# Score matmuls for the row maxima issued in pairs, in every second slot

## The chip, the cores and the metric

One core of a Trainium2 (trn2) chip runs the whole program. The metric is the device time of one execution in microseconds (us); the median of a few executions is compared. Engines: PE is TensorE, DVE is VectorE, ACT is ScalarE, POOL is GpSimd, SP issues most of the DMAs.

## What is computed

A cross-attention layer and a gated feed-forward layer, both with a residual, in float32. There are 4 batches of 1024 rows of 256 channels (`x`), and a context of 154 tokens a batch. 16 heads of 16 channels each; queries and keys are layer-normed per head.

```python
x = x + xattn(layernorm(x), ctx)     # q, k, v = x@Wq.T, ctx@Wk.T, ctx@Wv.T; q = ln(q)*SCALE; k = ln(k)
                                     # softmax(q @ k.T) @ v @ Wp.T + bp, 16 heads of 16
x = x + ffn(layernorm(x))            # sigmoid(xr @ W_r.T) * (relu(xk @ W_k.T)**2 @ W_v.T)
                                     # xr, xk: x mixed with the row before it, by mu_r, mu_k
```

The softmax needs the largest score of each row and head before the exponential. The kernel therefore computes the scores twice: once to find the maxima, and once, with the maxima already subtracted by two extra rows of the operands, for the exponential.

## The kernel before

The 4096 rows are cut into 8 blocks of 512 rows (`BLOCKS`); two blocks share a batch and so its keys. After a prologue that loads and splits weights and keys, a round `t` runs for each block, and a tail finishes the last blocks. The rounds are a software pipeline written out by hand, once per engine: in round `t`, PE does the attention of block `t`, the query projection and the maxima of block `t+1` (`n1`), the x transposes and queries of block `t+2` (`n2`), the output projection of block `t-1` (`p1`) and the feed-forward of blocks `t-2` and `t-3` (`p2`, `p3`). Every engine runs its own list strictly in order, and semaphores tie the lists together.

**Attends.** `attend(t, n, n)` (L421) is one score matmul into one of two PSUM banks `ps_a`, and `exponentials` (L719) on ACT reads it. There are 20 in a round (16 for the heads over the first 128 context tokens, 4 for the rest). Attend `n` waits until exponential `n-2` has been computed. After each five exponentials `weigh_values` (L446) multiplies by the values into `ps_o` (2 + 8 matmuls), and `values_transposed`, after ACT's copy of `ps_o`, transposes the result for DVE's `divide` (L971). PE's list (`one_round`, L505) puts other work between the attends, so that PE need not wait for ACT.

**Scores for the maxima.** For a block there are two key chunks `kc` of 128 channels (8 heads), and for each 10 units `u`. `score_unit(t, kc, u)` (L391) for `u` below 8 is one matmul (L401): 64 rows of `qh` (4 heads) against the masked keys `kmh` of those heads, 512 columns. An even unit takes operand rows 0 to 63 and writes bank 0 of `ps_b` (L168), an odd one takes rows 64 to 127 and writes bank 1. Units 8 and 9 hold the 26 remaining tokens (4 matmuls of 104 columns each, L406). A unit waits until DVE has read the maxima of the unit before the last, which used the same bank (`b_read`). DVE's `maxima` (L951) reduces a unit as soon as it is there; `join_maxima` (L964) joins both parts after unit 9, `maxima_transposed` (L415) on PE transposes the result through bank 0 of `ps_b`, `maxima_copy` (L713) on ACT copies it to `ct`, and SP places it in the operands of the attends. Unit 0 of the next chunk waits for that copy (`ct_copied`), as it writes the same bank.

**Where the units stand before.** In round `t`: `kc` 1 of block `t`, units 4 to 7, one behind each of attends 0 to 3, then 8 and 9 together behind attend 4; `kc` 0 of block `t+1`, units 0 and 1 together behind the value product that follows attend 6, then unit 2 ahead of attend 8, units 3 to 7 one to a slot up to attend 13, and 8 and 9 together behind attend 13; `kc` 1 of block `t+1`, units 0 to 3, one each behind attends 16, 17, 18 and 19.

**Other engines around it.** DVE's list (`one_round`, L1027) names the maxima in the same order and puts other work between them: in the first half `gate_values` (L1025), `divide`, `join_maxima`, the casts of `qh` (L949) and the first `mix` (L1013); then for block `t+1` maximum 2, `divide`, the second `mix`, maxima 3 and 4, `residual` (L994), maxima 5 and 6, `residual`, `x2_statistics` (L1003), maximum 7, `divide`, 8 and 9. At the round's end come `square_sums_q`, maxima 0 to 3 of `kc` 1 and `deviations` (L921, ten short operations), whose result POOL's `normalise_queries` (L1189) turns into the normed queries that `q_transposed` (L362, behind attend 3) transposes. ACT's list (L770) puts between the exponentials the copies of `ps_o`, the query copies `q_copy` (L675), and the `ffn_tanh` (L764). The feed-forward and projections share three PSUM banks `ps_w`; `free` (L325) makes PE wait until a bank's last reader is done. So `queries` (L356) behind attend 17 waits for the tanh of the gates.

Of the kernel before, what the change touches and what calls it, by code (L numbers as in the profile page):

```python
# [20 lines left out]
BLOCKS = B * N // T  # L21
# [32 lines left out]
def wait(eng, sem, value):  # L54
    if value > 0:
        eng.wait_ge(sem, value)
# [14 lines left out]
def xattn_ffn(nc, x, context, weights, aux, out):  # L71
# [3 lines left out]
    with ExitStack() as stack:  # L75
# [131 lines left out]
        def unit(t, kc, u):  # L207

            return 2 * UNITS * t + UNITS * kc + u
# [111 lines left out]
        def _(pe):  # L321
# [69 lines left out]
            def score_unit(t, kc, u):  # L391

                buf, q = t // 2 % 2, u % 2
                rows_ = slice(QUAD * q, QUAD * q + QUAD)
                if u == 0:
                    pe.wait_ge(qh_ready, KC * t + kc + 1)
                    pe.wait_ge(masked, KC * (t // 2) + kc + 1)
                    wait(pe, ct_copied, 2 * t + kc)
                wait(pe, b_read, unit(t, kc, u) - 1)
                if u < 2 * J:  # L400
                    pe.matmul(ps_b[:, q, :].rearrange("p (i m) -> p i m", i=4),  # L401
                              qh[rows_, kc, P * (u // 2):P * (u // 2) + P], kmh[rows_, buf, kc, :, 0:M0],
                              start=True, stop=True).then_inc(b_ready, 1)
                else:
                    for j in range(J):
                        last = pe.matmul(ps_b[:, q, 4 * M1 * j:4 * M1 * (j + 1)].rearrange("p (i m) -> p i m", i=4),  # L406
                                         qh[rows_, kc, P * j:P * j + P], kmh[rows_, buf, kc, :, M0:M],
                                         start=True, stop=True)
                    last.then_inc(b_ready, 1)

            def score_units(t, kc, first, last):
                for u in range(first, last + 1):
                    score_unit(t, kc, u)
# [7 lines left out]
            def attend(t, first, last):  # L421
                par, buf = t % 2, t // 2 % 2
                for n in range(first, last + 1):
                    gr, k = n // 5, n % 5
                    if n == 0:
                        pe.wait_ge(const_placed, t // 2 % 2 + 1)
                    if k in (0, 2):
                        r = 2 * (gr % 2) + k // 2
                        pe.wait_ge(stacked[r], 16 * 3 * (t + 1))
                        pe.wait_ge(keys_stacked[r], 16 * 3 * (t // 2 + 1))  # L430
                    if k == 0 and gr % 2 == 0:
                        for j in range(2):
                            pe.wait_ge(max_placed[j], 16 * (2 * t + gr // 2 + 1))
                    wait(pe, e_ready, EXPS * t + n - 1)
                    if k < 4:
                        h = 4 * gr + k
                        done = pe.matmul(ps_a[:, n % 2, :], kb[0:ROWS, buf, h // 2, h % 2, 0:M0],  # L437
                                         xq[0:ROWS, par, h // 2, :], start=True, stop=True)
                    else:
                        pe.wait_ge(kr_placed, t // 2 + 1)  # L440
                        for g in (2 * gr, 2 * gr + 1):
                            done = pe.matmul(ps_a[:, n % 2, :], kr[0:ROWS, buf, g, :], xq[0:ROWS, par, g, :],  # L442
                                             start=(g == 2 * gr), stop=(g == 2 * gr + 1))
                    done.then_inc(a_ready, 1)
# [33 lines left out]
            def x2_transposed(t, hf, bank):  # L478
                free(bank)
                pe.wait_ge(xn2_ready, 2 * (t + 1))  # L480
                transpose_tiles(xn, hf, bank, x2t_ready)
                reader[bank] = [(x2t_copied, 2 * t + hf + 1)]
# [16 lines left out]
            def ffn_values(t, hf, bank):  # L499
                free(bank)  # L500
                pe.wait_ge(kact_split, t + 1)
                project_parts(kah, kal, wv_high, wv_low, hf, bank, kv2_ready)
                reader[bank] = [(gated, 2 * t + hf + 1)]

            def one_round(t):  # L505

                n1, n2, p1, p2, p3 = t + 1, t + 2, t - 1, t - 2, t - 3

                attend(t, 0, 0)
                score_unit(t, 1, 4)  # L510
                if p3 >= 0:
                    ffn_values(p3, 0, 0)
                attend(t, 1, 1)
                score_unit(t, 1, 5)
                if p1 >= 0:
                    weigh_values(p1, 3)
                attend(t, 2, 2)
                score_unit(t, 1, 6)
                if p2 >= 0:
                    x2_transposed(p2, 0, 1)  # L520
                    x2_transposed(p2, 1, 2)
                attend(t, 3, 3)
                score_unit(t, 1, 7)
                if n1 < BLOCKS:
                    q_transposed(n1, 0, 0)
                    q_transposed(n1, 1, 1)
                if p1 >= 0:
                    values_transposed(p1, 3)
                attend(t, 4, 4)
                score_units(t, 1, 8, 9)  # L530
                if p3 >= 0:
                    ffn_values(p3, 1, 2)
                attend(t, 5, 5)
                if p1 >= 0:
                    o_transposed(p1, 0, 0)
                    o_transposed(p1, 1, 1)
                maxima_transposed(t, 1)
                attend(t, 6, 6)
                weigh_values(t, 0)
                if n1 < BLOCKS:  # L540
                    score_units(n1, 0, 0, 1)
                attend(t, 7, 7)
                if p2 >= 0:
                    ffn_keys(p2, 0, 2)
                if n1 < BLOCKS:
                    score_unit(n1, 0, 2)
                attend(t, 8, 8)
                values_transposed(t, 0)
                if t == 0:
                    for b, bank in ((1, 2), (2, 0), (3, 1)):  # L550
                        keys_transposed(b, bank)
                if p2 >= 0:
                    ffn_keys(p2, 1, 0)
                if n1 < BLOCKS:
                    score_unit(n1, 0, 3)
                attend(t, 9, 9)
                if p1 >= 0:
                    out_projection(p1, 0, 1)
                if n1 < BLOCKS:
                    score_unit(n1, 0, 4)  # L560
                attend(t, 10, 10)
                if p1 >= 0:
                    out_projection(p1, 1, 2)
                if n1 < BLOCKS:
                    score_unit(n1, 0, 5)
                attend(t, 11, 11)
                weigh_values(t, 1)
                if n1 < BLOCKS:
                    score_unit(n1, 0, 6)
                attend(t, 12, 12)  # L570
                if n2 < BLOCKS:
                    x1_transposed(n2, 0, 0)
                    x1_transposed(n2, 1, 1)
                if n1 < BLOCKS:
                    score_unit(n1, 0, 7)
                attend(t, 13, 13)
                values_transposed(t, 1)
                if n1 < BLOCKS:
                    score_units(n1, 0, 8, 9)
                if p2 >= 0:  # L580
                    ffn_gate(p2, 0, 2)
                attend(t, 14, 14)
                if p2 >= 0:
                    ffn_gate(p2, 1, 0)
                attend(t, 15, 15)
                if n1 < BLOCKS:
                    maxima_transposed(n1, 0)
                if n2 < BLOCKS:
                    queries(n2, 0, 1)
                attend(t, 16, 16)  # L590
                if n1 < BLOCKS:
                    score_unit(n1, 1, 0)
                weigh_values(t, 2)
                attend(t, 17, 17)
                if n1 < BLOCKS:
                    score_unit(n1, 1, 1)
                if n2 < BLOCKS:
                    queries(n2, 1, 2)
                attend(t, 18, 18)
                values_transposed(t, 2)  # L600
                if n1 < BLOCKS:
                    score_unit(n1, 1, 2)
                attend(t, 19, 19)
                if n1 < BLOCKS:
                    score_unit(n1, 1, 3)

            pe.wait_ge(aux_in, 16)
            for hf in range(2):
# [31 lines left out]
            for t in range(BLOCKS):  # L640
                one_round(t)
# [752 lines left out]
```

## Time and profile before

| | |
|---|---|
| runs (3) | 519.68, 522.36, 533.34 us; median 522.36 |
| profiled execution | 517.85 us, span 516.0 us, granted PE clock 0.92 |
| rounds | the first attend of rounds 0 to 7 starts at 51.86, 95.47, 142.04, 197.58, 251.75, 308.78, 367.39 and 420.89 us |
| the last round's attends end | about 458 us; the rest is the tail |

A timeline line gives start, duration, engine, line of the kernel, operation, output <- input, shape and count; in square brackets stands the time that the engine was idle before it and what ended that. Matmuls are pipelined, so their ends are modelled and the start of the next one is the better measure. Waits are put down to what came last.

### The profile page before, as it was taken

The page shows a single profiled execution, that of the slowest core. Times are in us where ns is not written, and L with a number is a line of the kernel's source. Part 1 is how long each engine was busy: PE and PEld are TensorE (multiplying, and loading weights), DVE is VectorE, ACT ScalarE, POOL GpSimd, SP SyncE. Part 2 cuts the span into 40 slices and gives each one's busy share as a digit, 9 for nine tenths or more (in the row PEclk, how much of TensorE's full clock was granted, in tenths as well). Part 3 has the DMA queues.
Part 4 walks back from the last instruction along what each step waited for, and adds up shares of the span by engine and source line. Part 5 has one row for each costly group of instructions (what it writes and reads, how often), then busy time and mean ns, then how long its engine had stood idle before and what let it go on. Part 6 is the DMA issues. An engine that isn't in the chain of part 4 may idle for free.

```text
span 516.0 us, 6192 instructions
## 1 busy us (share of the span) xinstructions
PE 430.8 (83%) x1954; PEld 259.9 (50%) x1954; DVE 302.8 (59%) x626; ACT 219.9 (43%) x399; POOL 180.0 (35%) x197
## 2 busy tenths in 40 slices
PE   3876997987898979898889979898889889985665
PEld 3443534454544645465555645556555535653434
DVE  5596645657259666755558835864656546413654
ACT  3533343554335444544444353543444255450402
POOL 3042333123017253506138503605232613353521
PEclk9987588999869999999899897998899899998989
DMA  8136060424102412151106120250006101101011
GB/s 283 47 74 165 1 152 15 114 44 123 42 1 61 105 57 60 40 125 43 42 0 166 41 69 7 73 128 8 1 0 166 41 3 35 49 1 41 1 41 41
DMA packets 23887, 32.29 MB, mean 63 GB/s; under 512 B 2992, under 2 KB 16176, under 8 KB 23856
## 3 DMA queue, kind: packets, MB, share of 16 engines
q1 hardware_dynamic: 21488, 26.40, 20.1%
q0 software_dynamic: 1008, 3.67, 2.1%
q10 hardware_dynamic: 1360, 1.84, 1.1%
q8 instruction: 16, 0.26, 0.2%
q14 instruction: 15, 0.12, 0.1%
HBM read 11.07 MB, written 4.19 MB: 30 GB/s over the span
## 4 chain that ended last, share of the span: by engine, by line
PE 60%; DVE 12%; issue 11%; ACT 7%; POOL 4%; SPq 3%; DMA 2%; ACTq 0%; DVEq 0%; POOLq 0%
PE ps_w L337 10%; PE ps_b L401 6%; PE ps_a L437 6%; PE ps_w L488 6%; PE ps_o L455 6%; PE ps_o L452 5%; PE ps_w L331 4%; PE ps_w L345 4%; PE ps_w L346 3%; PE ps_w L347 3%; PE ps_a L442 2%; DVE st L1007 2%; PE ps_o L463 2%; DVE nmax L956 1%; DVE ka L1019 1%
## 5 line engine op out<-in xcount | busy, mean ns | idle before, releaser
L727 ACT ACTIVATE e<-ps_a 128x512 f32<-128x512 f32 x160 | 96.1, 601 | 221.3 <-PE ps_a L437 159.0
L956 DVE TENSOR_REDUCE nmax<-ps_b 128x4 f32<-128x512 f32 x128 | 86.7, 687 | 103.2 <-PE ps_b L401 102.5
L401 PE MATMUL ps_b<-kmh,qh 64*128 64x512 f32 x128 | 62.7, 529 | 18.6 <-ACT ct L717 11.9
L437 PE MATMUL ps_a<-xq,kb 98*128 98x512 f32 x128 | 66.7, 525 | 4.3 <-POOL wv_low L1345 4.3
L401 PEld LDWEIGHTS ps_b<-kmh,qh 64*128 64x128 f32 x128 | 23.2, 195 | 65.7 <-issue 48.2
L437 PEld LDWEIGHTS ps_a<-xq,kb 98*128 98x128 f32 x128 | 25.4, 199 | 36.4 <-issue 29.2
L488 PE MATMUL ps_w<-ka,w 128*128 128x512 f32 x64 | 33.5, 653 | 9.9 <-DVE ka L1019 9.9
L337 PE MATMUL ps_w<-w,x1t 128*128 128x256 f32 x128 | 35.6, 429 | 6.5 <-ACT rt L768 5.6
L452 PE MATMUL ps_o<-e,vr 128*128 128x512 f32 x64 | 36.9, 660 | 0.0
L337 PE MATMUL ps_w<-w,xd 128*128 128x256 f32 x128 | 34.8, 423 | 2.5 <-DVE xd L1019 2.5
L455 PE MATMUL ps_o<-e,vm 128*32 128x512 f32 x256 | 36.7, 647 | 0.0
L1249 POOL TENSOR_TENSOR nm<-mv,minus_one 128x4 f32<-128x4 f32 x8 | 2.0, 245 | 91.5 <-DVE mv L1010 91.5
L1193 POOL TENSOR_TENSOR qn<-qn,qst 128x512 f32<-128x512 f32 x14 | 14.5, 1059 | 53.4 <-DVE qst L919 53.4
L337 PEld LDWEIGHTS ps_w<-w,x1t 128*128 128x128 f32 x128 | 26.3, 215 | 13.4 <-issue 7.9
L1279 POOL TENSOR_SCALAR rt<-rt 128x1024 f32<-128x1024 f32 x8 | 8.9, 1115 | 65.9 <-ACT rt L768 65.9
L337 PEld LDWEIGHTS ps_w<-w,xd 128*128 128x128 f32 x128 | 26.6, 212 | 8.3 <-issue 3.8
L974 DVE RECIPROCAL rl<-ps_o 128x16 f32<-128x16 f32 x32 | 8.2, 256 | 38.2 <-PE ps_o L463 38.2
L1283 POOL TENSOR_TENSOR rt<-rt,x 128x512 f32<-128x512 f32 x14 | 20.1, 1432 | 22.1 <-DVE rt L1025 21.9
L442 PE MATMUL ps_a<-xq,kr 98*128 98x512 f32 x64 | 25.8, 485 | 0.0
L345 PE MATMUL ps_w<-wv_high,oh 128*128 128x256 f32 x64 | 21.4, 335 | 5.1 <-ACT x2t L751 3.2
L1208 POOL TENSOR_TENSOR ql<-x1t,qh 128x512 fp32r<-128x512 f32 x16 | 20.8, 1320 | 11.5 <-DVE qh L949 11.4
L488 PEld LDWEIGHTS ps_w<-ka,w 128*128 128x128 f32 x64 | 12.4, 207 | 20.6 <-issue 20.4
(151 smaller groups left out, 854.2 us busy)
## 6 DMA issues: line engine op xcount, KB each, us to landing
xq<-qh SPq DMA_DIRECT2D x64, 128.0 KB, 2.9
x_in<-x SPq DMA_DIRECT2D x8, 512.0 KB, 3.7
xq<-ql SPq DMA_DIRECT2D x32, 128.0 KB, 2.4
xb<-x SPq DMA_DIRECT2D x8, 512.0 KB, 3.3
out<-rt POOLq DMA_DIRECT2D x7, 512.0 KB, 3.7
kb<-kmh SPq DMA_DIRECT2D x32, 77.0 KB, 2.1
kb<-kml SPq DMA_DIRECT2D x16, 77.0 KB, 2.1
w<-weights ACTq DMA_DIRECT2D x2, 512.0 KB, 8.8
```

Of the source, the lines that this page charges most:

```text
L331: last = pe.transpose(ps_w[:, bank, P * j:P * j + P], src[:, j, P * hf:P * hf + P], ident)
L337: last = pe.matmul(ps_w[:, bank, C * (j % 2):C * (j % 2) + C], src[:, kc, P * j:P * j + P], w[:, kc, KEPT[weight], :], start=(kc == 0), st ...
L345: pe.matmul(tile, high[:, kc, rows_], w_high[:, kc, :], start=(kc == 0), stop=False)
L401: pe.matmul(ps_b[:, q, :].rearrange("p (i m) -> p i m", i=4), qh[rows_, kc, P * (u // 2):P * (u // 2) + P], kmh[rows_, buf, kc, :, 0:M0], ...
L437: done = pe.matmul(ps_a[:, n % 2, :], kb[0:ROWS, buf, h // 2, h % 2, 0:M0], xq[0:ROWS, par, h // 2, :], start=True, stop=True)
L442: done = pe.matmul(ps_a[:, n % 2, :], kr[0:ROWS, buf, g, :], xq[0:ROWS, par, g, :], start=(g == 2 * gr), stop=(g == 2 * gr + 1))
L452: pe.matmul(ps_o[:, :], vr[:, b % 2, gr, :], e[:, (EXPS * t + 5 * gr + 4) % RING, :], start=True, stop=False, skip_group_check=True)
L455: last = pe.matmul(ps_o[SLOT * k:SLOT * k + SLOT, :], vm[:, b, 4 * gr + k, :], e[:, (EXPS * t + 5 * gr + k) % RING, :], start=False, stop= ...
L488: last = pe.matmul(ps_w[:, bank, :], w[:, kc, KEPT[FK], P * hf:P * hf + P], xk[:, kc, :], start=(kc == 0), stop=(kc == KC - 1))
L727: nc.scalar.activation(e[:, (EXPS * t + n) % RING, :], ps_a[:, n % 2, :], ACT.Exp).then_inc(e_ready, 1)
L956: ins = dve.tensor_reduce(nmax[:, 0, u // 2, q, :], ps_b[:, q, :].rearrange("p (i m) -> p i m", i=4), AX_X, ALU.max, negate=True)
L1208: pool.tensor_tensor(ql[:, hf, :], qf[:, hf, :], qh[:, hf, :].bitcast(F32), ALU.subtract).then_inc(ql_ready, 1)
```

## The change

Only PE's list changes; what is computed, and the lists of the other engines, stay. Of two neighbouring single units the first is moved behind the attend (or other work) that stood between them, to stand directly ahead of the second. Pairs 0,1 of `kc` 0 and the tails 8,9 stood together already. `score_units` calls `score_unit` for each unit in turn, with the same waits.

```diff
                 attend(t, 0, 0)
-                score_unit(t, 1, 4)
...
                 attend(t, 1, 1)
-                score_unit(t, 1, 5)
+                score_units(t, 1, 4, 5)
...
                 attend(t, 2, 2)
-                score_unit(t, 1, 6)
...
                 attend(t, 3, 3)
-                score_unit(t, 1, 7)
+                score_units(t, 1, 6, 7)
...
                     ffn_keys(p2, 0, 2)
-                if n1 < BLOCKS:
-                    score_unit(n1, 0, 2)
                 attend(t, 8, 8)
...
                     ffn_keys(p2, 1, 0)
                 if n1 < BLOCKS:
-                    score_unit(n1, 0, 3)
+                    score_units(n1, 0, 2, 3)
                 attend(t, 9, 9)
                 if p1 >= 0:
                     out_projection(p1, 0, 1)
-                if n1 < BLOCKS:
-                    score_unit(n1, 0, 4)
                 attend(t, 10, 10)
                 if p1 >= 0:
                     out_projection(p1, 1, 2)
                 if n1 < BLOCKS:
-                    score_unit(n1, 0, 5)
+                    score_units(n1, 0, 4, 5)
                 attend(t, 11, 11)
                 weigh_values(t, 1)
-                if n1 < BLOCKS:
-                    score_unit(n1, 0, 6)
                 attend(t, 12, 12)
...
                     x1_transposed(n2, 1, 1)
                 if n1 < BLOCKS:
-                    score_unit(n1, 0, 7)
+                    score_units(n1, 0, 6, 7)
                 attend(t, 13, 13)
...
                 attend(t, 16, 16)
-                if n1 < BLOCKS:
-                    score_unit(n1, 1, 0)
                 weigh_values(t, 2)
                 attend(t, 17, 17)
                 if n1 < BLOCKS:
-                    score_unit(n1, 1, 1)
+                    score_units(n1, 1, 0, 1)
...
                 attend(t, 18, 18)
                 values_transposed(t, 2)
-                if n1 < BLOCKS:
-                    score_unit(n1, 1, 2)
                 attend(t, 19, 19)
                 if n1 < BLOCKS:
-                    score_unit(n1, 1, 3)
+                    score_units(n1, 1, 2, 3)
```

## Rows read from the trace of the kernel before

**Rows 1.** The page, part 1: busy us, share of the span, instructions
```profile
PE 430.8 (83%) x1954; PEld 259.9 (50%) x1954; DVE 302.8 (59%) x626; ACT 219.9 (43%) x399; POOL 180.0 (35%) x197
```

**Rows 2.** The page, part 4: the chain that ended last, by engine
```profile
PE 60%; DVE 12%; issue 11%; ACT 7%; POOL 4%; SPq 3%; DMA 2%; ACTq 0%; DVEq 0%; POOLq 0%
```

**Rows 3.** Waits: who waited for whom, us in total, times, longest
```profile
PE ps_b L401 <- ACT ct L717: 11.9, 8, 2.2
```

**Rows 4.** Timeline of PE, round 6: pair 0,1, keys, unit 2, attend, transposes
```profile
387.61 0.50 PE L401 MATMUL ps_b<-kmh,qh 64*128 64x512 f32 x2
...
388.37 1.88 PE L488 MATMUL ps_w<-ka,w 128*128 128x512 f32 x4
390.18 0.50 PE L401 MATMUL ps_b<-kmh,qh 64*128 64x512 f32 x1
390.61 0.50 PE L437 MATMUL ps_a<-xq,kb 98*128 98x512 f32 x1
390.94 0.60 PE L463 MATMUL ps_o<-aux_sb,osb 128*128 128x128 f32 x4
```

**Rows 5.** Timeline of PE, round 7: the keys and the transposes, no unit between
```profile
436.59 1.88 PE L488 MATMUL ps_w<-ka,w 128*128 128x512 f32 x4
...
438.54 0.60 PE L463 MATMUL ps_o<-aux_sb,osb 128*128 128x128 f32 x4
```

**Rows 6.** Timeline of PE, round 3: units 3, 5, 6, 7, 9; attend 16 to queries
```profile
221.89 0.49 PE L401 MATMUL ps_b<-kmh,qh 64*128 64x512 f32 x1
...
226.69 0.50 PE L401 MATMUL ps_b<-kmh,qh 64*128 64x512 f32 x1
...
229.41 0.50 PE L401 MATMUL ps_b<-kmh,qh 64*128 64x512 f32 x1
...
231.14 0.50 PE L401 MATMUL ps_b<-kmh,qh 64*128 64x512 f32 x1
...
233.78 0.65 PE L406 MATMUL ps_b<-kmh,qh 64*128 64x104 f32 x4 [0.69 <-DVE nmax L956]
...
240.61 0.59 PE L437 MATMUL ps_a<-xq,kb 98*128 98x512 f32 x1
242.89 0.47 PE L401 MATMUL ps_b<-kmh,qh 64*128 64x512 f32 x1 [1.70 <-ACT ct L717]
...
245.35 0.50 PE L437 MATMUL ps_a<-xq,kb 98*128 98x512 f32 x1
...
247.66 1.97 PE L337 MATMUL ps_w<-w,x1t 128*128 128x256 f32 x8 [1.39 <-ACT rt L768]
```

**Rows 7.** Timeline of DVE: second mix and maximum 7 of round 3, second mix of round 4
```profile
220.92 1.41 DVE L1019 SCALAR_TENSOR_TENSOR xd<-xd,aux_sb,x2t 128x512 f32<-128x512 f32 x2
...
233.07 0.66 DVE L956 TENSOR_REDUCE nmax<-ps_b 128x4 f32<-128x512 f32 x1
...
276.57 3.38 DVE L1019 SCALAR_TENSOR_TENSOR xd<-xd,aux_sb,x2t 128x512 f32<-128x512 f32 x2
```

**Rows 8.** Windows (busy us by engine, PEclk): gates of rounds 3, 4; start of round 5
```profile
234.37:238.21 3.84, 3.84 (x20) 3.36 (x19) 3.73 (x7) 1.09 (x2) 3.68 (x4) 1.00 0.00 0
290.03:295.53 5.50, 5.50 (x20) 4.53 (x19) 5.29 (x13) 1.09 (x2) 5.34 (x5) 0.69 0.00 0
311.00:319.00 8.00, 8.00 (x26) 3.47 (x26) 4.41 (x15) 1.25 (x4) 3.30 (x3) 0.57 0.01 2
```

**Rows 9.** Timeline of PE: attend 18 and the query transposes, rounds 0/1 and 2/3
```profile
93.00 0.58 PE L437 MATMUL ps_a<-xq,kb 98*128 98x512 f32 x1
...
102.38 1.09 PE L331 MATMUL ps_w<-aux_sb,qn 128*128 128x128 f32 x8 [0.20 <-POOL qn L1193]
...
195.11 0.58 PE L437 MATMUL ps_a<-xq,kb 98*128 98x512 f32 x1
...
206.04 0.66 PE L331 MATMUL ps_w<-aux_sb,qn 128*128 128x128 f32 x4
```

## The prediction

> **What bounds the kernel now.** I read the busy shares first: TensorE (PE) works 83% of the span, VectorE (DVE) 59% [rows 1]. The chain that ended last agrees: 60% of it is PE [rows 2]. So the stage loop is bound by PE's one in-order stream, and what shortens that stream shortens the kernel, unless a wait takes the room. Then the waits: the moved matmuls wait 8 times, 11.9 us together, for ScalarE's (ACT's) copy of the transposed maxima [rows 3]. Last the timeline of rounds, where the price of a unit and the order behind each wait can be seen [rows 4 to 9]. All times are the profiled execution's: 517.85 us, 1.85 us outside its span of 516.0. The runs shown have a median of 522.36, 4.5 above it; I work out a difference and take it from the median.
>
> **What a pair removes.** Units alternate between operand rows 0 to 63 and 64 to 127 and between two banks. Where two already stand together (pair 0,1), PE shows both as one group of 0.50 us, and pair and attend take 388.37 - 387.61 = 0.76 us to the ffn keys; a single unit and its attend take 390.94 - 390.18 = 0.76 too [rows 4]. So the second unit of a pair is as good as free. What a single unit adds: from the ffn keys over a unit and an attend to the transposes is 390.94 - 388.37 = 2.57 us in round 6 [rows 4]; the same stretch in round 7, which has no unit there, is 438.54 - 436.59 = 1.95 [rows 5]. That is 0.62 us, and its own pitch of 0.43 (390.18 to 390.61) is the lower price. The diff joins 7 pairs in rounds 0 to 6 and 2 in round 7: 7 x 7 + 2 = 51. Gross that is 51 x 0.43 = 22 to 51 x 0.62 = 32 us of PE. How much of it arrives I follow through one round, in three stretches; the example is round 3, at a granted clock of 1.00 in its second half [rows 8].
>
> **Stretch A, key chunk 0 of the next block (units 2 to 7, then the tails 8 and 9).** Units 2, 4 and 6 join 3, 5 and 7: some 1.8 us less PE. But unit 9 writes the bank of unit 7, so it waits until DVE has read 7; and DVE reads, in order, 6, a residual, the x2 statistics, then 7. In round 3 unit 6 starts at 229.41 and that read begins at 233.07 [rows 6, 7]; unit 9 already stalls 0.69 us and starts at 233.78 [rows 6]. After the change unit 6 starts behind attend 12 and the x1 transposes, which fill the time up to unit 7: 231.14 - 229.41 - 0.43 = 1.30 later, and with units 2 and 4 gone ahead of it 2 x 0.62 = 1.24 earlier: 229.41 + 0.06. So DVE ends where it did, unit 9 starts where it did, and PE waits about 2.4 us instead of 0.69. Gain of stretch A: 0. Also pair 4,5 needs maximum 3, which now stands behind a division and the gate mix. Two maxima and a division at some 0.7 us each (0.66 in the row) and a mix of 1.41 make 3.5 us [rows 7], 4.0 with DVE's start lag; PE needs from pair 2,3 to pair 4,5 what it needs from unit 3 to unit 5 less the unit between, 226.69 - 221.89 - 0.62 = 4.2 us [rows 6]: no stall. In round 4 the mix took 3.38 us beside GpSimd [rows 7]: if it stays so, 2 us of stall. It will start some 2 us later, when part of GpSimd's work is over, so I take 1 us in all for rounds 2 and 4 (bounds 0 and 5).
>
> **Stretch B, from the gate matmuls to attend 18.** Unit 0 of key chunk 1 stood right behind attend 16 and waited 1.70 us for ACT's copy, with the value product queued behind it [rows 6]. Moved behind attend 17, the copy is hidden by that product. In round 3 attend 16 starts at 240.61, so the product could start at 240.95 and, 2.05 us long, let attend 17 start at 243.0 instead of 245.35: 2.35 us gained. The next wait is late by as much as before: the queries wait 1.39 us for ACT's tanh [rows 6], which follows the exponential of attend 17, so the lag of 2.31 us from attend 17 to the queries stays. Attend 18, behind the queries, comes 2.35 us earlier. Four such rounds (2 to 5) give 9.4; rounds 0 and 1, with no tanh but a shorter wait, 2.05 each; round 6, whose wait is the longest, 2.6. Sum 16.1 us. If ACT's own queue were the limit (copy, two normalisations, exponential) it would be 0.3 less a round.
>
> **Stretch C, from attend 18 to the query transposes of the next round.** Units 2, 4 and 6 are gone as singles. In round 3 it takes 206.04 - 195.11 = 10.93 us [rows 9]. It can't fall below the path through ACT's query copies, DVE's deviations and GpSimd's normalisation: in round 1 PE waited for that at 102.38, 9.38 us behind attend 18 at 93.00 [rows 9]. Unit by unit I come to 9.6 at full clock, two waits inside (the tanh of the other half ahead of the ffn values, 0.6; DVE ahead of unit 7, 0.4). That is 1.33 us in each of the five starts of rounds 2 to 6: 6.7. Round 1 sits on the floor already: 0. Round 7 gives 1.2 (two units), round 0's first half 0.9 (there DVE's deviations hold unit 7). Sum 8.8 us. From the query transposes to the next pair 0,1 nothing changes.
>
> **The clock.** The longer wait ahead of unit 9 stands just before the gates. With a wait about as long as round 3's the clock fell there in round 4 (0.69 granted, so for more than half of it the 1.2 GHz level) and not in round 3 (1.00): 5.50 against 3.84 us for the same work [rows 8]. For rounds 2 and 3 I charge 1.66 us once, between none and both. The falls at round starts (0.57 in round 5 [rows 8]) I leave: PE's waits ahead of them become shorter, but I can't say how many go. If all went, some 9 us more would be gained.
>
> **Sum.** A -1.0, B 16.1, C 8.8, clock -1.7: 22 us less. 517.85 - 22 = 496; from the median, 522.36 - 22 = 500 us.
>
> The page "TensorEngine Tiling (Array Packing)" of the Trainium skill, section "Performance Considerations", says that tiling speeds up the matmuls but not the emptying of PSUM, which may become the next limit. By that rule the whole of stretches A and C would be lost to DVE; the trace agrees for A, where unit 9 waits for a maximum already, and not for C, where DVE keeps up until the deviations. The time by it is the first rival's.
>
> **Rivals.**
> 1. DVE takes everything but the ACT wait: each pair meets a DVE that is busy with the work that stood between two single maxima. For it: unit 9's stall, DVE's in-order queue. Against: DVE is 59% busy, and C has 3.7 us of PE work between pairs against 1.3 for two maxima. Then B's 16.1 stay, C goes, and A costs a 2 us stall in each of rounds 2 to 5: 16 - 8 = 8 us, about 514.
> 2. The pairs don't overlap at the new places (the second unit waits for its own bank): 0.43 us x 30 pairs outside A = 13 us back; gain 9 to 11, about 512. Against: in every round the standing pair 0,1 shows one group [rows 4].
> 3. Slower: the longer wait ahead of unit 9 drops PE to 1.2 GHz from the gates up to attend 17. At full clock that is 6.24 us to attend 16 plus 2.4 us, which double: 8.6 us in each of rounds 2 to 6, 43 us; 500 + 43 - 1.7, about 541. It decides for slower above 24 / 5 = 4.8 us lost in each of these rounds. Against: round 4's fall cost 1.66 us and was over within the stretch.
>
> **How the numbers follow.** My case 0.78, rival 1 0.10, rival 2 0.06, rival 3 0.06. The range: upwards, my sum without the second bound of A (4 more) and with both clock falls (1.7 more) gives 506, and I go on to 512 to take in rivals 1 and 2 in part; downwards, 9 us of clock and 1.7 not lost give 489. A difference of 2%, 10.4 us, is about what a measurement of this kernel can tell from no change: faster means below 511.9. My case is nearly always faster, rival 2 on the edge, rival 1 the same: faster 0.80, same 0.14, slower 0.06.
>
> **What would show it.** Right: in all rounds the maxima matmuls stand as groups of two with a pitch near 0.43; no wait for ACT's ct copy ahead of them, but the tanh wait ahead of the queries stays near 1.4; unit 9's wait for DVE grows from 0.69 to some 2.4 us and it still starts some 4.4 us behind unit 6; attend 17 follows attend 16 by 2.4 instead of 4.7. Wrong: waits for DVE ahead of unit 3 or 5 in most rounds (rival 1), pairs of 0.9 us (rival 2), a granted clock near 0.5 from the gates to attend 17 (rival 3), or the query transposes waiting long for GpSimd, so that C's floor is higher than 9.4.

## The result, and the profile after

The kernel after takes 492.87 us (median of 4 runs, 487.18 to 495.03), the kernel before in the same comparison 521.02 (517.32 to 533.34). The ratio is 0.945, with an interval of 0.932 to 0.958. Predicted were 500 us and a gain of 22; measured is a gain of 28. The profiled execution took 491.83 us, its span 490.0, at a granted clock of 0.909 (before: 0.920). Ratios here leave disturbed runs out, so they need not be the quotient of two medians shown.

Part 1 of the page after (busy us, share of the span, instructions; against [rows 1]):

```profile
PE 407.9 (83%) x1954; PEld 254.8 (52%) x1954; DVE 296.7 (61%) x626; ACT 218.6 (45%) x399; POOL 179.2 (37%) x197
```

PE lost 22.9 us of busy time with not one instruction less: the second units overlap the first. Its share stayed at 83%, so PE still bounds the kernel, as the chain that ended last says too (part 4 of the page; against [rows 2]):

```profile
PE 65%; DVE 13%; ACT 8%; issue 6%; SPq 3%; DMA 2%; POOL 2%; ACTq 0%; DVEq 0%; POOLq 0%
```

The waits after (us in total, times, longest; against [rows 3]):

```profile
PEld ps_b L406 <- DVE nmax L944: 16.6, 14, 2.6
PE ps_b L406 <- DVE nmax L944: 13.9, 6, 2.4
```

The wait of the units for ACT's `ct` copy is down from 11.9 us in 8 places to 0.9 us in one, in the prologue. What stands now is the wait of the tail units 8 and 9 (L406) for DVE: PE idles 13.9 us in 6 places, against 4.4 us in 6 places before. The line of PEld, the load of their weights, counts most of the same waits over again (14.7 of its 16.6 us). Where the wait stands is seen in the timeline of PE in round 3 (start, duration, then the instruction; against [rows 6]):

```profile
219.29 0.50 PE L401 MATMUL ps_b<-kmh,qh 64*128 64x512 f32 x2
219.72 0.50 PE L437 MATMUL ps_a<-xq,kb 98*128 98x512 f32 x1
220.05 0.60 PE L463 MATMUL ps_o<-aux_sb,osb 128*128 128x128 f32 x4
220.59 0.65 PE L406 MATMUL ps_b<-kmh,qh 64*128 64x104 f32 x4
223.66 0.65 PE L406 MATMUL ps_b<-kmh,qh 64*128 64x104 f32 x4 [2.43 <-DVE nmax L944]
224.25 3.67 PE L337 MATMUL ps_w<-w,xd 128*128 128x256 f32 x8
...
232.16 0.58 PE L437 MATMUL ps_a<-xq,kb 98*128 98x512 f32 x1
...
234.53 0.49 PE L437 MATMUL ps_a<-xq,kb 98*128 98x512 f32 x1
234.96 0.50 PE L401 MATMUL ps_b<-kmh,qh 64*128 64x512 f32 x2
236.84 1.97 PE L337 MATMUL ps_w<-w,x1t 128*128 128x256 f32 x8 [1.38 <-ACT rt L756]
```

Pair 6,7 is one group of 0.50 us with a pitch of 0.43 (219.29 to 219.72). Unit 9 starts 4.37 us behind unit 6, as it did before (229.41 to 233.78), and waits 2.43 us instead of 0.69. Attend 17 follows attend 16 by 2.37 us instead of 4.74. The queries still wait 1.38 us for the tanh. Why unit 9 waits is in DVE's list in round 3, between the maxima of 6 and 7 (against [rows 7]):

```profile
219.82 0.69 DVE L944 TENSOR_REDUCE nmax<-ps_b 128x4 f32<-128x512 f32 x1 [2.13 <-PE ps_b L401]
220.43 0.68 DVE L988 TENSOR_TENSOR x<-ps_w,xb 128x512 f32<-128x512 f32 x1
221.21 1.41 DVE L995 BATCH_NORM_STATS2 st<-x 128x6 f32<-128x256 f32 x4
222.66 0.38 DVE L998 BATCH_NORM_AGGREGATE mv<-st 128x2 f32<-128x6 f32 x4
222.95 0.66 DVE L944 TENSOR_REDUCE nmax<-ps_b 128x4 f32<-128x512 f32 x1
```

DVE had idled 2.13 us, reads unit 6 at once, and then does a residual and the x2 statistics, 2.5 us of work, before it reads unit 7, which lies ready beside 6.

The clock, in windows (width, busy us by engine, then the granted clock, DMA share, GB/s): first the gates up to attend 15 of rounds 2 to 6 (against [rows 8]), then from shortly behind attend 18 to the query transposes at the starts of rounds 3 to 5, and the first two thirds of the tail.

```profile
172.06:178.02 5.96, 5.96 (x19) 4.87 (x19) 5.70 (x13) 1.09 (x2) 5.85 (x4) 0.63 0.01 1
224.25:229.76 5.51, 5.51 (x20) 4.58 (x19) 4.82 (x12) 1.09 (x2) 5.35 (x5) 0.69 0.00 0
276.67:283.23 6.56, 6.56 (x20) 5.32 (x19) 6.29 (x13) 1.09 (x2) 6.44 (x4) 0.57 0.00 0
329.42:334.91 5.49, 5.49 (x20) 4.50 (x19) 4.83 (x12) 1.09 (x2) 5.33 (x5) 0.69 0.00 1
380.25:385.74 5.49, 5.49 (x19) 4.54 (x19) 2.47 (x3) 0.60 (x1) 5.33 (x5) 0.69 0.00 0
...
188.00:196.35 8.35, 7.87 (x41) 4.21 (x41) 7.35 (x20) 5.92 (x13) 3.26 (x4) 1.00 0.34 78
239.88:248.09 8.21, 7.74 (x41) 4.20 (x41) 7.24 (x19) 5.76 (x12) 3.26 (x4) 1.00 0.01 2
291.93:301.57 9.64, 9.18 (x50) 5.15 (x48) 7.55 (x20) 6.50 (x13) 3.25 (x4) 1.00 0.32 76
...
419.01:455.29 36.28, 26.83 (x126) 18.09 (x125) 10.60 (x24) 11.48 (x21) 14.40 (x13) 0.86 0.04 15
455.29:477.57 22.28, 15.55 (x56) 10.53 (x57) 10.88 (x10) 3.26 (x6) 9.81 (x8) 0.77 0.07 24
```

All five gate stretches lie partly at the 1.2 GHz level and take 5.5 to 6.6 us; the same work took 3.84 in rounds 2 and 3 before. The three round starts are all at 1.00, with 1.00 in round 6 and 0.83 in round 2 beside them; in windows of the same kind, before had 0.50 to 0.82 in four of the five.

The span by stretches (starts of PE groups, after less before):

| stretch | measured | predicted |
|---|---|---|
| A: pair 0,1 to the gates, 7 rounds | +2.3 | +1.0 |
| B: gates to attend 18, 7 rounds | -12.7 | -16.1, +1.7 for the clock |
| C: attend 18 to the query transposes, round 0's first half, and round 6's attend 18 to the gates of round 7 | -17.0 | -8.8 |
| query transposes to the next pair 0,1 | -1.8 | 0 |
| tail, from the gates of round 7 on | +3.6 | 0 |
| up to the first attend | -0.4 | 0 |
| sum | -26.0 | -22.2 |

### The profile page after: what moved, and what is told of

Read it like the earlier page. It is cut to its first block, busy times and chain, and to the rows that moved or that the text cites. A ratio compares the mean times of both kernels' runs of the same rounds, so it can differ in the third digit from the quotient of the medians.

```text
span 490.0 us, 6192 instructions
## 1 busy us (share of the span) xinstructions
PE 407.9 (83%) x1954; PEld 254.8 (52%) x1954; DVE 296.7 (61%) x626; ACT 218.6 (45%) x399; POOL 179.2 (37%) x197
## 3 DMA queue, kind: packets, MB, share of 16 engines
q10 hardware_dynamic: 1360, 1.84, 1.1%
## 4 chain that ended last, share of the span: by engine, by line
PE 65%; DVE 13%; ACT 8%; issue 6%; SPq 3%; DMA 2%; POOL 2%; ACTq 0%; DVEq 0%; POOLq 0%
PE ps_w L337 13%; PE ps_o L455 6%; PE ps_w L488 6%; PE ps_a L437 6%; PE ps_o L452 6%; PE ps_w L331 5%; PE ps_b L401 4%; PE ps_w L345 4%; PE ps_w L346 3%; PE ps_w L347 3%; PE ps_a L442 3%; DVE st L995 2%; DVE nmax L944 2%; PE ps_o L463 2%; DMA w<-weights 2%
## 5 line engine op out<-in xcount | busy, mean ns | idle before, releaser
L944 DVE TENSOR_REDUCE nmax<-ps_b 128x4 f32<-128x512 f32 x128 | 85.0, 685 | 89.7 <-PE ps_b L401 89.1
L437 PE MATMUL ps_a<-xq,kb 98*128 98x512 f32 x128 | 64.5, 515 | 5.6 <-POOL wv_low L1333 4.7
L401 PE MATMUL ps_b<-kmh,qh 64*128 64x512 f32 x128 | 40.3, 522 | 4.2 <-DVE nmax L944 2.9
L488 PE MATMUL ps_w<-ka,w 128*128 128x512 f32 x64 | 34.7, 673 | 9.9 <-DVE ka L1007 9.9
L337 PE MATMUL ps_w<-w,xd 128*128 128x256 f32 x128 | 40.6, 477 | 2.5 <-DVE xd L1007 2.5
L337 PEld LDWEIGHTS ps_w<-w,xd 128*128 128x128 f32 x128 | 30.6, 244 | 10.0 <-issue 3.8
L401 PEld LDWEIGHTS ps_b<-kmh,qh 64*128 64x128 f32 x128 | 15.0, 191 | 33.5 <-issue 22.8
L406 PE MATMUL ps_b<-kmh,qh 64*128 64x104 f32 x128 | 18.4, 314 | 13.9 <-DVE nmax L944 13.9
L442 PE MATMUL ps_a<-xq,kr 98*128 98x512 f32 x64 | 27.3, 512 | 0.0
L406 PEld LDWEIGHTS ps_b<-kmh,qh 64*128 64x128 f32 x128 | 15.2, 215 | 19.6 <-DVE nmax L944 16.6
L345 PE MATMUL ps_w<-wv_high,oh 128*128 128x256 f32 x64 | 19.9, 310 | 6.5 <-ACT x2t L739 2.8
```

The lines of the kernel that those rows point to most:

```text
L337: last = pe.matmul(ps_w[:, bank, C * (j % 2):C * (j % 2) + C], src[:, kc, P * j:P * j + P], w[:, kc, KEPT[weight], :], start=(kc == 0), st ...
L345: pe.matmul(tile, high[:, kc, rows_], w_high[:, kc, :], start=(kc == 0), stop=False)
L488: last = pe.matmul(ps_w[:, bank, :], w[:, kc, KEPT[FK], P * hf:P * hf + P], xk[:, kc, :], start=(kc == 0), stop=(kc == KC - 1))
L944: ins = dve.tensor_reduce(nmax[:, 0, u // 2, q, :], ps_b[:, q, :].rearrange("p (i m) -> p i m", i=4), AX_X, ALU.max, negate=True)
```

## The experiments

None of them leaves out computation. Medians are set against before in the same series (519.5 us for the first four, 519.6 for the next three, 526.2 for the last three); before's own runs reach from 508 to 530 us in them, so a difference of a few us between medians is not clear of that spread.

Most of the spread goes with the clock: the 32 runs of before in these series lie within 4.2 us of a straight line (least squares) from 510 us at a mean granted clock of 0.936 to 528 at 0.897. An estimate, from each run's time less that line at its own clock, takes the clock's share out. By it the whole change is 29 us faster than before, and the three kernels that follow are 18 us faster, 1 slower and 11 faster. The medians give 21.1 faster, 6.4 slower and 15.4 faster, and against before's fastest run in that series, 509.12 us at 0.936, they are 11 faster, 17 slower and 5 faster. The signs hold in all three, the sizes depend on where the clock falls.

**Each stretch by itself.** Three kernels are before with one stretch paired. The first joins only pair 0,1 of `kc` 1:

```diff
                 attend(t, 16, 16)
-                if n1 < BLOCKS:
-                    score_unit(n1, 1, 0)
                 weigh_values(t, 2)
                 attend(t, 17, 17)
                 if n1 < BLOCKS:
-                    score_unit(n1, 1, 1)
+                    score_units(n1, 1, 0, 1)
```

> Only pair 0,1 of key chunk 1 is joined, behind attend 17 (7 pairs). My theory (stretch B is won by taking ACT's copy of the maxima off PE's path, not by the pairing): 14 to 17 us faster than before, no wait for the ct copy ahead of unit 0, unit 9 still waits 0.7 us and the clock at the gates falls no more often than before. Rival (the gain is the PE time of the second units): 7 x 0.43 to 7 x 0.62, so 3 to 4.3 us faster.

Measured: 498.42 us (495.88 to 502.43), 21.1 less. The wait for `ct` is gone from the list of waits. That is some 4 us more than expected. The windows of this kernel show where from: the round starts of rounds 3 and 5, and the gates of rounds 3 and 4.

```profile
188.10:199.07 10.97, 10.32 (x50) 5.53 (x48) 7.84 (x20) 5.97 (x12) 4.36 (x4) 1.00 0.35 82
227.39:231.20 3.81, 3.81 (x18) 3.33 (x18) 3.71 (x7) 1.09 (x2) 3.65 (x4) 1.00 0.00 0
279.19:283.00 3.81, 3.81 (x11) 3.06 (x11) 3.71 (x7) 0.00 (x0) 3.65 (x4) 0.55 0.00 0
293.40:304.29 10.89, 10.23 (x49) 5.49 (x47) 7.84 (x20) 5.96 (x12) 4.36 (x4) 1.00 0.28 67
```

The start of round 5 stood at 0.57 before [rows 8] and is at 1.00 here, though its units are still single. From the second queries to the query transposes of rounds 2 to 6 this kernel needs 11.6, then four times 12.5 us; before needed 15.4, 12.5, 14.0, 15.6 and 14.1. That is 10 us less in a stretch that the edit doesn't touch, more than the surplus. In the profiled executions the stretch that it does touch, gates to attend 18, is 17.2 us shorter, about what was expected; 3.4 were given back between the query transposes and the next pair 0,1, and 1.9 in the tail.

The second joins only units 2 to 7 of `kc` 0:

```diff
-                if n1 < BLOCKS:
-                    score_unit(n1, 0, 2)
                 attend(t, 8, 8)
...
-                    score_unit(n1, 0, 3)
+                    score_units(n1, 0, 2, 3)
...
-                    score_unit(n1, 0, 5)
+                    score_units(n1, 0, 4, 5)
...
-                    score_unit(n1, 0, 7)
+                    score_units(n1, 0, 6, 7)
```

> Only pairs 2,3 and 4,5 and 6,7 of key chunk 0 are joined (21 pairs). My theory (unit 9 waits for DVE's maximum 7, which comes when it came before): no gain, between 0 and 8 us slower, the upper end if the longer wait of some 2.4 us ahead of unit 9 drops the clock at the gates in most rounds. Rival (the second units' PE time counts): 21 x 0.62 = 13 us faster.

Measured: 525.90 us (522.62 to 529.75), 6.4 more. Fewer PE microseconds, a longer kernel. Unit 9 in round 2 on the timeline of PE:

```profile
181.75 0.65 PE L406 MATMUL ps_b<-kmh,qh 64*128 64x104 f32 x4 [2.42 <-DVE nmax L950]
```

and windows of the first part of the gates right behind it, and of those of round 3:

```profile
182.33:187.00 4.67, 4.67 (x15) 3.85 (x15) 4.50 (x12) 1.08 (x2) 4.51 (x4) 0.65 0.00 0
240.71:245.00 4.29, 4.29 (x11) 3.47 (x11) 4.05 (x12) 0.00 (x0) 4.17 (x3) 0.50 0.00 0
```

Round 3's gates were at 1.00 before [rows 8], and so were round 2's; in this kernel all five windows of this kind lie between 0.50 and 0.69. Here the clock fell once more behind the gates, between attends 16 and 18, where unit 0 still waits for the `ct` copy: in rounds 2 and 3 the way from the gates to attend 18 takes 18.6 and 19.3 us, before 14.6 and 14.9. Stretch A itself is only 1.4 us longer than before. So this part alone gains nothing, most of its loss is the clock's, and the rival of 13 us gained falls.

The third joins units 2,3 of `kc` 1 at the end of a round and 4,5 and 6,7 at its start:

```diff
                 attend(t, 0, 0)
-                score_unit(t, 1, 4)
...
-                score_unit(t, 1, 5)
+                score_units(t, 1, 4, 5)
...
-                score_unit(t, 1, 7)
+                score_units(t, 1, 6, 7)
...
-                    score_unit(n1, 1, 3)
+                    score_units(n1, 1, 2, 3)
```

> Only pairs 2,3 and 4,5 and 6,7 of key chunk 1 are joined (23 pairs, at the round starts). My theory: 1.3 us less from attend 18 to the query transposes in each of rounds 2 to 6 at full clock, 8 to 9 us in all, and up to 16 if the falls of the clock at the round starts go too. Rival (DVE becomes the limit here as well, as the deviations stand between maxima 3 and 4): 0 to 3 us. Second rival (full PE price): 23 x 0.62 = 14 us without any change of the clock.

Measured: 504.14 us (502.69 to 510.07), 15.4 less: at the upper end, as with the clock's falls gone. Its trace agrees: attend 18 to the query transposes takes 9.62 to 9.63 us at a granted clock of 1.00 at the starts of rounds 3 to 6, where before took 10.9 to 14.0.

The three add up: -21.1 + 6.4 - 15.4 = -30.1, and the whole change gave -28.2. As each median has a spread of some 7 us, so close an agreement is partly luck. A kernel with the second and third together, and units 0 and 1 of `kc` 1 single as before:

> Pairs of key chunk 0 (2,3 to 6,7) and those of the round starts joined, pair 0,1 of chunk 1 not: unit 0 stays behind attend 16. My theory (the parts add up: A alone 6.4 us slower, C alone 15.4 faster): 7 to 11 us faster than before, with the ct waits of 11 us still there. Rival (the pairs support each other, and what A saves comes through once the round starts are shorter): 15 us or more faster than before.

Measured: 513.96 us (509.11 to 514.98), 5.6 less, ratio 0.994 (0.988 to 0.999), too little to count as faster. The parts would give 9.0, and 7 to 11 were expected: a miss. The wait for `ct` stands in it again (11.9 us, 8 times), as it must. In its trace stretch C gains all that it gained alone, and the way from the gates to attend 18 loses 9.5 us: the clock fell at the gates in all five rounds, and again between attends 16 and 18 in rounds 3 and 4.

**Is it the place or the pair?** Unit 0 of `kc` 1 is only moved behind the value product, and stays single:

```diff
                 attend(t, 16, 16)
+                weigh_values(t, 2)
                 if n1 < BLOCKS:
                     score_unit(n1, 1, 0)
-                weigh_values(t, 2)
                 attend(t, 17, 17)
```

> No pair is joined; unit 0 of key chunk 1 alone moves behind the value product, still ahead of attend 17. My theory (the wait for ACT's copy is what counts in stretch B): 9 to 12 us faster than before, the 11 us of ct waits in the rounds, and 3 to 5 us slower than with pair 0,1 joined. Rival (the wait only turns into the tanh wait ahead of the queries): 0 to 3 us.

Measured: 509.41 us (503.46 to 512.61), 10.1 less: by the medians, moving the unit past the wait is worth that without any pairing. The trace agrees for the place: gates to attend 18 is 10.2 us shorter than before. But the kernel is 11 us slower than with the pair, not 3 to 5. In this kernel's windows, the starts of rounds 3 to 6 are:

```profile
198.00:208.33 10.33, 9.66 (x40) 5.54 (x40) 7.16 (x18) 4.55 (x10) 4.36 (x4) 0.83 0.12 27
252.00:262.18 10.18, 9.53 (x46) 4.89 (x44) 7.84 (x20) 5.91 (x12) 4.36 (x4) 1.00 0.01 2
307.30:317.62 10.32, 9.65 (x40) 5.55 (x40) 7.16 (x18) 4.54 (x10) 4.35 (x4) 0.83 0.10 21
361.00:371.48 10.48, 9.83 (x47) 5.18 (x45) 7.83 (x20) 5.97 (x12) 4.37 (x4) 1.00 0.01 2
```

Two of the four fell. From the second queries to the query transposes those two take 15.7 us, the other two 12.5: 6.4 us. From attend 16 to attend 17 the single unit costs 4.4 us in seven rounds; round 7's start is 4.1 longer and those of rounds 1 and 2 together 1.7. These make up the 16.5 us between the two profiled executions (512.61 and 496.07), of which this kernel's is the slowest of its four runs. By the line through before's runs the two kernels are 5 us apart, so the rest of the 11 would be the clock's. What makes the clock fall in one start and not in the next, the runs don't tell.

**The wait that the pairs lengthen.** If DVE's order between maxima 6 and 7 is what stretch A loses to, another order must give it back. After, with DVE's list changed and nothing else:

```diff
                 if n1 < BLOCKS:
-                    maxima(n1, 0, 5, 6)
+                    maxima(n1, 0, 5, 7)
                 if p1 >= 0:
                     residual(p1, 1, 2)
-                    x2_statistics(p1)
-                if n1 < BLOCKS:
-                    maxima(n1, 0, 7, 7)
                 divide(t, 1)
                 if n1 < BLOCKS:
                     maxima(n1, 0, 8, 9)
                     join_maxima(n1, 0)
+                if p1 >= 0:
+                    x2_statistics(p1)
```

> The changed kernel, with DVE's list changed too: maximum 7 right behind 6, then the residual, the division, maxima 8 and 9, the join, and the x2 statistics last. My theory (the wait of 2.4 us ahead of unit 9 comes from the residual and the statistics that stand between maxima 6 and 7, and it costs itself and the falls of the clock at the gates): the wait shrinks to under 0.5 us in all rounds, the gates run at a granted clock near 1.00, and the time falls by 14 us (six waits of 2.35) to 24 us (with the clock) against the changed kernel: 469 to 480 us. Rival (the wait only moves to the join, or to ACT, which then waits for the later statistics): 0 to 4 us faster than the changed kernel.

Measured: 462.76 us (461.54 to 464.46), 30.1 less than after, ratio to before 0.899 (0.890 to 0.909). It beats both kernels, and the near end of its expectation by 6 us. Its PE in round 3, from pair 6,7 to the gates:

```profile
211.31 0.50 PE L401 MATMUL ps_b<-kmh,qh 64*128 64x512 f32 x2
...
212.60 1.23 PE L406 MATMUL ps_b<-kmh,qh 64*128 64x104 f32 x8
213.78 1.99 PE L337 MATMUL ps_w<-w,xd 128*128 128x256 f32 x8
```

The first tail unit stands 1.18 us ahead of the gates; after, it stood 3.66 ahead (220.59 to 224.25). So 2.48 us are gained here. DVE at that place:

```profile
211.84 1.29 DVE L944 TENSOR_REDUCE nmax<-ps_b 128x4 f32<-128x512 f32 x2 [2.13 <-PE ps_b L401]
213.04 0.68 DVE L988 TENSOR_TENSOR x<-ps_w,xb 128x512 f32<-128x512 f32 x1
...
214.26 1.08 DVE L947 TENSOR_REDUCE nmax<-ps_b 128x16 f32<-128x416 f32 x2
```

Both units of the pair are read in one go, and the rest follows. And the gates, rounds 2 and 6 of the five windows, all alike:

```profile
166.24:170.08 3.84, 3.84 (x20) 3.36 (x19) 3.67 (x15) 1.08 (x2) 0.11 (x1) 1.00 0.42 137
...
355.87:359.71 3.84, 3.84 (x20) 3.36 (x19) 3.42 (x13) 0.60 (x1) 0.11 (x1) 1.00 0.41 137
```

All five are at 1.00 and 3.84 us. In these runs the falls there go with the wait ahead: five in five with the long one (after, the run of A alone, and that of A and C), none in five with it gone.

Where 6 us more than expected can come from: the profiled executions are 27.4 us apart (491.83 and 464.46), 16.2 of it from the tails to the gates and 9.8 at the gates. A wait of 2.43 us of which 0.6 stays looks like a gain of 1.8 a round, and 2.48 came. A kernel further below, with no wait left there, shows both tail units as one group that holds the gates off by 0.59 us; after needs 3.66, so its wait of 2.43 cost 3.07, since it breaks up the overlap of units 8 and 9 as well. The 0.64 that 2.48 is above 1.84 makes some 3.8 us in the six rounds with that wait, and the tail took 1.9 us less than after (69.05 against 70.99).

The same edit of DVE's list on the kernel before:

> The kernel before, with the same new order in DVE's list and no pairs. My theory: only the 0.7 us ahead of unit 9 in five or six rounds go, 3 to 5 us faster than before, perhaps 2 more where the clock fell at the gates; the new order is worth little without the pairs. Rival (the order of DVE's list is what limits the kernel in any case): 10 us or more faster than before.

Measured: 514.59 us (504.96 to 517.32), 5.0 less, ratio 0.992 (0.984 to 1.000): within what was expected, but not for the reason given. In its profiled execution (515.99 us) the way from pair 0,1 to the gates is 8.3 us shorter than before and the gates, all at 1.00, are 4.9 shorter. Behind them 7.4 us are lost again up to attend 18, where the clock fell in rounds 2, 3 and 6 and unit 0 waits longer for the copy than before [rows 3]:

```profile
PE ps_b L401 <- ACT ct L717: 14.0, 8, 3.3
```

So the new order pays only with other pairs in place: 5 us on before, 30 on after, and 17 on a kernel with all pairs but those of stretch A (the two runs that follow). Stretch B, which takes that wait away, is the likeliest reason; the order with B alone was not run.

**Without stretch A.** After with units 2 to 7 of `kc` 0 single as before:

> The changed kernel without stretch A: units 2 to 7 of key chunk 0 stay single, the other pairs are joined. My theory (the parts add up, A is a loss of some 6 us as DVE's list stands): 31 to 37 us faster than the kernel before, so 3 to 9 faster than the changed kernel, with no long wait ahead of unit 9 and no fall of the clock at the gates. Rival (A's pairs save their PE time): 8 to 13 us slower than the changed kernel.

Measured: 485.93 us (482.54 to 487.64), 6.9 less than after: three of the seven pairs in a round made the kernel slower as it stood. Most of that is the clock: the five gates take 22.5 us together, after 29.0. Unit 9 on the timeline of PE in round 3:

```profile
221.60 0.65 PE L406 MATMUL ps_b<-kmh,qh 64*128 64x104 f32 x4 [0.69 <-DVE nmax L950]
```

and the windows of the gates of rounds 3 and 4:

```profile
222.18:226.03 3.85, 3.85 (x20) 3.37 (x19) 3.75 (x7) 1.09 (x2) 3.69 (x4) 1.00 0.00 0
272.19:276.03 3.84, 3.84 (x11) 3.14 (x11) 3.73 (x7) 0.00 (x0) 3.68 (x4) 0.56 0.00 0
```

With the short wait the clock still fell in two of the five gates here, which the expectation had ruled out.

The same with DVE's new order:

> As the run without stretch A, with the new order in DVE's list as well. My theory (A's pairs are worth their PE time once maximum 7 doesn't wait behind the statistics): 10 to 14 us slower than the kernel with all pairs and the new order (462.8), so 473 to 477 us, for 21 single units at 0.5 to 0.62 us. Rival (the new order alone makes the gain of 30 us, A's pairs add nothing): 460 to 465 us.

Measured: 468.45 us (465.56 to 471.84), 5.7 slower than the version with all pairs, where 10 to 14 were expected: a miss in size. On its timeline of PE in round 3 the tails wait for nothing:

```profile
215.39 0.66 PE L406 MATMUL ps_b<-kmh,qh 64*128 64x104 f32 x8
215.98 1.99 PE L337 MATMUL ps_w<-w,xd 128*128 128x256 f32 x8
```

It takes 0.59 us from the tails to the gates, 1.18 with the pairs of stretch A. From pair 0,1 to the gates round 3 takes 16.73 us here and 15.63 with those pairs, so 1.1 us arrives; with the 0.59 that is still lost to DVE the pairs save 1.69.

**Is it the rows?** In the best version the first matmul of each pair is issued a second time, to the same rows and bank (63 matmuls, 5 of them in the prologue):

```diff
+                if twice:
+                    pe.matmul(ps_b[:, q, :].rearrange("p (i m) -> p i m", i=4),
+                              qh[rows_, kc, P * (u // 2):P * (u // 2) + P], kmh[rows_, buf, kc, :, 0:M0],
+                              start=True, stop=True)
```

> The changed kernel with the new order in DVE's list, and in each pair of units 0 to 7 the first matmul is issued twice, the same operand rows into the same bank: 58 more matmuls in the rounds. My theory (the second unit of a pair is free because it has other operand rows): a repeat with the same rows costs 0.2 to 0.43 us each, so 12 to 25 us slower than the same kernel without repeats (462.8). Rival (any further matmul of this kind is nearly free behind the first, as the cost lies in the change to and from it): under 4 us slower.

Measured: 476.85 us (475.24 to 480.93), 14.1 more, 0.22 for each. On its timeline of PE in round 3 (L401 is the repeat, L405 the pair):

```profile
213.14 0.50 PE L401 MATMUL ps_b<-kmh,qh 64*128 64x512 f32 x1
213.15 0.73 PE L405 MATMUL ps_b<-kmh,qh 64*128 64x512 f32 x2
213.81 0.50 PE L441 MATMUL ps_a<-xq,kb 98*128 98x512 f32 x1
```

The pitch from the pair to the attend grew from 0.43 to 0.67. The matmul that repeats the rows and the bank costs time; the one on the other rows and the other bank costs none. Which of the two, rows or bank, makes the difference was not separated.

The page "TensorE: Matmul & The Clock Gate" of the Trainium skill, "Part 3: Packing small matmuls — row/col tiling", says that matmuls on different row groups run at once and that each further one adds only an issue of about 4 ns. The pair agrees: group and pitch are those of a single unit, 0.50 and 0.43 us.

## Why the prediction was right

The forecast of 500 us was 7 us too high; its mechanism held in all three stretches. What was mis-sized is the clock, in two places and with opposite signs, and that these errors partly cancel is luck.

- **The price of a pair.** Right. In 42 of the 51 joined pairs both units start together, with a pitch of 0.43 where nothing holds up what follows. In the other nine the second starts 0.3 to 1.2 us behind the first: pair 6,7 at the starts of rounds 0 and 3 to 6 (0.4 of waiting was forecast there), pair 4,5 at the starts of rounds 1 and 2, and pair 4,5 of `kc` 0 in rounds 0 and 4. Rival 2, which wanted that everywhere, falls; a matmul repeated on the same rows and bank costs 0.22 us, the second unit of a pair nothing.
- **Stretch A: gain 0.** Right in its mechanism: unit 9 starts 4.37 us behind unit 6 as before, the 1.8 us of PE are waited for. Unit 9's wait was forecast at 2.4 and is 2.43. The stall in round 4 was smaller than feared (its second mix took 2.01 us instead of 3.38); yet A lost 2.3 us in place of 1.0, most of it in the first two rounds (+1.8 of the sum). In round 0 unit 5 waits 0.68 us for DVE, the sign of rival 1; the rest was not looked into further. Alone, with the clock, it lost 6.4 us by the medians.
- **Stretch B: 16.1.** The ACT wait went, and the next wait, for the tanh, stayed at 1.38. Round 3 became 0.70 us shorter in this stretch although its gates took 1.67 longer by the clock: 2.37 gained against 2.35 forecast. Round 3 was a favourable example: its ACT wait was 1.70, that of rounds 2, 4 and 5 was 1.42, and without the clock these gained 2.1. Rounds 0 and 1 gained 2.8 and 3.3 where 2.05 was forecast. Without the clock, B gained 17.6 in all (12.7 + 4.9, the sum of the five gate windows after less before's), 1.5 above the term.
- **Stretch C: 8.8 at an unchanged clock.** Right at full clock: four of the five starts take 9.62 to 9.64 us from attend 18 to the query transposes, where 9.6 were forecast, and round 3 gained 1.31 against 1.33. But 17.0 us came, since the falls of the clock there went as well. The prediction named them, 9 us if all went, could not say how many would go, and left them out. From the query transposes to the next pair 0,1, where nothing was to change, rounds 3 to 6 became 0.5 us shorter each, in the run of C alone as well.
- **The clock: the step that failed in size, to both sides.** At the gates it charged 1.7 us, one fall for rounds 2 and 3 together. Both fell, and round 4's gates went deeper than before: the five gates took 4.9 us more. At the round starts it took nothing, and 8 us came. A net gain of 3.3 us stood where a loss of 1.7 was forecast. That is the largest part of what the forecast lacked: the profiled executions are 26.0 us apart and not 22.2 (the medians 28). The tail, which was put at nothing, took 3.6 us more: its first two windows stand at 0.86 and 0.77, before's at 0.95 and 0.84. Why the tail's clock changed was not tried.

Windows of the tail before, for that comparison:

```profile
448.68:482.19 33.51, 24.05 (x127) 15.68 (x125) 10.60 (x24) 11.47 (x21) 14.42 (x13) 0.95 0.05 16
482.19:503.62 21.43, 14.37 (x57) 10.44 (x57) 10.89 (x10) 3.37 (x6) 9.83 (x8) 0.84 0.07 25
```

Rival 1 (DVE takes all but the ACT wait) has the place right for A and the size wrong: DVE takes all that A's pairs free, but rounds 2 to 5 lost 0.0 to 0.8 us each in that stretch, not 2. For C it fails, as C alone gained 15 us. Rival 3 has its place right and its size wrong: the clock does fall at the gates, in each round, but a fall costs 1.7 to 2.7 us and is over by attend 15, far from the 4.8 a round from which it would have decided. That it stays so short goes with stretch B. In A alone and in A with C, where unit 0 still waits for the `ct` copy, the clock fell a second time behind attend 16 in two of five rounds, and gates to attend 18 took up to 20.1 us, against 14.2 to 15.3 in rounds 2 to 5 of after. In the six kernels with pair 0,1 of `kc` 1 joined it stands at 1.00 from attend 15 to attend 18 in rounds 2 to 6.

The "PSUM Bottleneck" passage in "Performance Considerations" of the page "TensorEngine Tiling (Array Packing)" of the Trainium skill says that emptying PSUM may become the limit. In A that is what happened, but by order and not by rate: DVE stood idle for 2.13 us ahead of maximum 6 and was 61% busy, and the new order, with 6 and 7 read back to back, gave 30 us.

## What to carry to other kernels

When two matmuls are joined on one engine, join what empties their banks on the other engine as well: a pair asks for both banks at once, and an in-order list that was right for singles now holds the second bank behind work that nobody waits for. Test the parts of such a change one by one: here three of seven pairs cost 7 us until another engine's list was changed, and then gained 6. And look for the gain of a moved instruction behind it as well as in it: moving one unit past its wait was worth 10 us by the medians without any pairing, and a better order on DVE was worth 5 us on the kernel before and 17 to 30 with other pairs in place.

## What the runs showed of the hardware that was not expected

- One wait of 1.8 to 2.4 us of PE ahead of the gates was followed by a fall of the granted clock in five of five rounds, in three kernels. One of 0.7 to 1.0 us was followed by it in two or three of five rounds, in five kernels. In the four kernels with DVE's new order, where no wait stands there, no round fell. A fall there cost 1.7 to 2.7 us in after, beyond the wait itself.
- A wait between two matmuls that would run side by side costs more than its length: 2.43 us shown, 3.07 lost (0.59 from the tails to the gates without it, 3.66 with it, in round 3).
- The second mix of DVE took 3.38 us in round 4 of before [rows 7], where it started 14.9 us behind the query transposes, and 2.01 in round 4 of after, where it started 16.5 behind them; in round 3, at the same two distances, it took 1.41 in both. GpSimd worked on the next batch's keys beside it in round 4 and not in round 3. That this made the mix longer was not tried.
